# Attention in a fused layer: how queries and keys reach the row-tiled score products

**Trace summary.** How to read it: one execution, slowest core, us unless ns; L and a number is a source line. 1 busy time by engine, 2 the same in 40 slices (tenths; PEclk the granted TensorE clock), 3 DMA queues, 4 the chain that set the end, 5 groups by cost and what they waited for, 6 DMA issues and landing times.

```text
span 794.8 us, 14584 instructions
## 1 busy us (share of the span) xinstructions
PE 740.9 (93%) x4860; PEld 586.6 (74%) x4860; DVE 622.3 (78%) x1372; ACT 480.6 (60%) x949; POOL 371.1 (47%) x358
## 2 busy tenths in 40 slices
PE   5788888988698999999999999999999999999996
PEld 3566777766476787878877787877788788878785
DVE  3357777677687788989898987998787887978776
ACT  3577667665464567666666656565565656555653
POOL 5267777666768426697755636324022120202200
PEclk7799999998799999999999999999999999999999
DMA  6000000004010101010010101010110101011041
GB/s 187 1 2 2 2 3 2 2 2 160 3 54 1 54 1 54 0 53 37 17 53 0 53 0 55 1 54 1 54 54 1 53 2 54 0 53 53 0 127 34
DMA packets 15352, 26.63 MB, mean 34 GB/s; under 512 B 2368, under 2 KB 11584, under 8 KB 13120
## 3 DMA queue, kind: packets, MB, share of 16 engines
q1 hardware_dynamic: 15296, 25.91, 9.8%
HBM read 23.68 MB, written 2.23 MB: 33 GB/s over the span
## 4 chain that ended last, share of the span: by engine, by line
PE 73%; POOL 12%; ACT 6%; DVE 4%; issue 4%; DMA 0%; ACTq 0%; DVEq 0%; POOLq 0%
PE bank L637 58%; POOL PR L1346 3%; PE bank L518 2%; PE bank L476 2%; PE bank L442 2%; PE bank L449 1%; POOL ST L1351 1%; PE bank L492 1%; ACT PR L843 1%; PE bank L456 1%; DVE hlo L1225 1%; ACT ST L823 1%; POOL rows L1412 1%; DVE hf L1220 1%; PE bank L668 1%
## 5 line engine op out<-in xcount | busy, mean ns | idle before, releaser
L969 ACT ACTIVATE sa<-bank 128x512 f32<-128x512 f32 x256 | 152.6, 596 | 199.5 <-PE bank L637 195.5
L1220 DVE TENSOR_TENSOR hf<-bank,sa 128x512 f32<-128x512 f32 x256 | 176.2, 688 | 88.7 <-PE bank L637 64.2
L1225 DVE TENSOR_TENSOR hlo<-hf,hhi 128x512 fp32r<-128x512 f32 x256 | 182.3, 712 | 0.0
L942 ACT ACTIVATE hhi<-hf 128x512 fp32r<-128x512 f32 x256 | 159.8, 624 | 9.9 <-DVE hf L1220 9.3
L637 PE MATMUL bank<-xhi,W1hi 128*128 128x512 f32 x256 | 109.2, 427 | 12.0 <-POOL xlo L1486 10.3
L1346 POOL TENSOR_TENSOR PR<-PR,CAUS 128x512 f32<-128x512 f32 x64 | 88.3, 1401 | 47.5 <-ACT PR L843 47.5
L637 PE MATMUL bank<-hhi,W2hi 128*128 128x512 f32 x256 | 100.7, 393 | 1.0 <-DVE hlo L1225 1.0
L637 PE MATMUL bank<-xhi,W3hi 128*128 128x512 f32 x256 | 101.3, 396 | 0.2
L637 PE MATMUL bank<-xhi,W1lo 128*128 128x512 f32 x256 | 101.1, 395 | 0.0
L637 PE MATMUL bank<-xhi,W3lo 128*128 128x512 f32 x256 | 101.1, 395 | 0.0
L637 PE MATMUL bank<-xlo,W3hi 128*128 128x512 f32 x256 | 100.8, 394 | 0.0
(11 more groups left out here) (142 smaller groups left out, 1291.7 us busy)
## 6 DMA issues: line engine op xcount, KB each, us to landing
GB<-gate_rows SPq DMA_DIRECT2D x16, 1024.0 KB, 4.7
X<-x SPq DMA_DIRECT2D x8, 256.0 KB, 5.3
ST<-w SPq DMA_DIRECT2D x2, 1024.0 KB, 8.4
out<-X SPq DMA_DIRECT2D x8, 256.0 KB, 6.4
RP<-rope SPq DMA_DIRECT2D x1, 1024.0 KB, 5.5
gate_rows<-GS SPq DMA_DIRECT2D x16, 8.0 KB, 1.3
Wqkg<-wqkg SPq DMA_DIRECT2D x1, 192.0 KB, 3.6
ID<-ident SPq DMA_DIRECT2D x1, 64.0 KB, 2.6
```

Of the source, the lines that this page charges most:

```text
L942: nc.scalar.activation(hs[k % 4][0][:], hf[k % 2][:], ACT.Copy)\
L969: nc.scalar.activation(sa[k % 2][:], bank[k % 2][:], ACT.Silu)\
L1220: tt(hf[k % 2][:], bank[2 + k % 2][:], sa[k % 2][:], ALU.mult)\
L1225: tt(hs[k % 4][1][:], hf[k % 2][:], hs[k % 4][0][:].bitcast(F32), ALU.subtract)\
```

**Timings so far.**

| | before |
|---|---|
| median of 3 runs | 792.66 us |
| the profiled execution | 796.66 us, its span 794.8 us |
| first scores start | 39.58 us |
| scores of step 3 to scores of step 4 | 102.17 to 123.54 us |
| first product of the mixture | 209.30 us |
| busy in the span: TensorE, VectorE, ScalarE, GpSimd | 93%, 78%, 60%, 47% |

**Task.**

```python
def _L0_attn_a_ref(x, w_qkv, w_gated, w_proj, gn_weight, gn_bias):
    q, k, v = split(x @ w_qkv.T)                 # 16 heads of 8 channels
    q, k = _rope_xpos(q, k, Tx)                  # rotated and scaled by position
    scores = einsum('bhtd,bhsd->bhts', q, k) * HEAD_DIM ** (-0.5)
    scores = scores * mask[None]                 # causal, decays by gamma of the head
    y = einsum('bhts,bhsd->bhtd', scores, v)
    yn = group_norm(y)                           # over each head's channels and all tokens
    return (silu(x @ w_gated.T) * yn) @ w_proj.T

x = x + _L0_attn_a_ref(_layernorm(x), ...)
x = x + _L0_ffn_ref(_layernorm(x), ...)          # mixture of 4 experts, 2 chosen
x = x + _L0_attn_b_ref(_layernorm(x), ...)       # a diagonal state space layer
x = x + _L0_ffn_ref(_layernorm(x), ...)
```

**Modification.** Queries and keys are turned once, as whole 128 by 128 pieces, in halves of 256 tokens (`turn_qk`), and copied to `QKT`. A DMA writes each half to a scratch in DRAM, and four DMAs read it back, each to the first 8 of 32 partitions, into `ST`, of which there are now two, zeroed at the start. The scores read `ST` as plain float32: 8 rows of each 32 hold data. The high and low parts, their turns and their copies are gone. The uses of banks 6 and 7 are dealt out anew, and the turned queries for the state's product are read from `QKT`.

```diff
-            ST = alloc(att, "ST", [P, STACK])
-            QS = alloc(att, "QS", [P, NC, HG, P], F32R)
-            KS = alloc(att, "KS", [P, NC, HG, P], F32R)
+            ST = [alloc(att, f"ST{i}", [P, 2, HG, 2, HT]) for i in range(2)]
+            QKT = [alloc(att, f"QKT{i}", [P, 2, 2, HT]) for i in range(2)]
...
-            here = [("T", n + 2, 0), ("sq", n + 1, 0), ("sk", n + 1, 0), ("v", n + 1, 0),
-                    ("sq", n + 1, 1), ("sk", n + 1, 1), ("qk", n + 2, 0), ("gn", n - 1, 0),
-                    ("sq", n + 1, 2), ("g", n + 1, 0), ("sk", n + 1, 2), ("qk", n + 2, 1),
-                    ("sq", n + 1, 3), ("sk", n + 1, 3), ("proj", n - 1, 0), ("qt", n + 1, 0)]
+            here = [("T", n + 2, 0), ("qt", n + 1, 1), ("v", n + 1, 0), ("qk", n + 2, 0),
+                    ("gn", n - 1, 0), ("qk", n + 2, 1), ("g", n + 1, 0), ("qt", n + 2, 0),
+                    ("proj", n - 1, 0)]
...
+            def stack(m, half):
+                sp.wait_ge(qkT_ready, 2 * m + half + 1)
+                if m:
+                    sp.wait_ge(parts_in[(m - 1) % 2][half], 64 * ((m - 1) // 2 + 1))
+                sp.dma_start(parts[half].rearrange("h d t -> (h d) t"),
+                             QKT[m % 2][:, half].rearrange("p j t -> p (j t)")).then_inc(parts_out[half], 16)
+                sp.wait_ge(parts_out[half], 16 * (m + 1))
+                if m > 1:
+                    sp.wait_ge(sc_ready, 16 * (m - 2) + 8 * half + 8)
+                else:
+                    sp.wait_ge(st_zero, 2)
+                heads = parts[half].rearrange("(g i) d t -> i d g t", i=HG)
+                for i in range(HG):
+                    sp.dma_start(ST[m % 2][ROW * i:ROW * i + HD, half]
+                                 .rearrange("p g j t -> p g (j t)"), heads[i])\
+                        .then_inc(parts_in[m % 2][half], 16)
...
+            sp.wait_ge(sc_ready, 16 * (B - 1))
             sp.dma_start(W1raw, w1.rearrange("e d f -> d e f")).then_inc(w_in[0], 16)
...
+            def turn_qk(m, half):
+                ps = free_for(pe, "qt", m, half)
+                pe.wait_ge(qk_ready, 2 * m + half + 1)
+                for j in (0, 1):
+                    for i in range(NC // 2):
+                        c = NC // 2 * half + i
+                        mm = pe.transpose(ps[:, j * HT + i * P:j * HT + (i + 1) * P],
+                                          QK[m % 3][:, 1 - j, c, :], ID[:])
...
-                pe.wait_ge(sq_ready, k + 1)
-                pe.wait_ge(sk_ready, k + 1)
+                pe.wait_ge(parts_in[n % 2][c // 2], 64 * (n // 2 + 1))
...
-                        mm = pe.matmul(bank[i][:, hg * P:(hg + 1) * P], KS[rows_, c, hg, :],
-                                       QS[rows_, c, hg, :], start=True, stop=True)
+                        cs = slice(c % 2 * P, (c % 2 + 1) * P)
+                        mm = pe.matmul(bank[i][:, hg * P:(hg + 1) * P], ST[n % 2][rows_, c // 2, hg, 0, cs],
+                                       ST[n % 2][rows_, c // 2, hg, 1, cs], start=True, stop=True)
...
-            def high_part(m, half):
-            def copy_stack(side, m, c):
-            def low_half(m, half):
+            def copy_qk(m, half):
...
-            act.wait_ge(st_zero, 1)
             step(-2)
...
-            nc.gpsimd.memset(ST[:], 0.0).then_inc(st_zero, 1)
+            for v in ST:
+                nc.gpsimd.memset(v[:], 0.0).then_inc(st_zero, 1)
```

More of the change, by code:

```diff
@@ L48 @@
 ROW = 32
-STACK_BANK = {"sq": (0, 1, 0, 0), "sk": (1, 0, 1, 1)}
 BEHIND = 3
 LATE, PARTS = 16 * 4, 16 * 6
[L56 to L59, removed]
+HT = T // 2
+HEADS = P // HD
 def constants():
@@ L139, in build @@
         bank = [ctx.enter_context(nc.psum_tensor(f"bank{i}", [P, 512], F32)) for i in range(8)]
+        parts = nc.dram_tensor("parts", (2, HEADS, HD, T), F32, kind="Internal").ap()
         gate_rows = nc.dram_tensor("gate_rows", (2, P * NC * E), F32, kind="Internal").ap()
@@ L195, in build @@
             PR = alloc(att, "PR", [P, 8, HG, P])
-            qT = [alloc(att, f"qT{i}", [P, T]) for i in range(2)]
             SAME = alloc(att, "SAME", [P, P])
@@ L205, in build @@
             gs6, gmv, gst, gsm = group[:, 0:6], group[:, 6:8], group[:, 8:10], group[:, 10:15]
-        W1raw, W3raw = (ST[:, i * E * F:(i + 1) * E * F].rearrange("p (e f) -> p e f", e=E)
+        W1raw, W3raw = (ST[0][:, i].rearrange("p g j t -> p (g j t)").rearrange("p (e f) -> p e f", e=E)
                         for i in range(2))
@@ L249, in build @@
         a_ve, a_rs, a_xn = sem("a_variance"), sem("a_rstd"), sem("a_normed")
-        KINDS = {"T": 1, "qk": 1, "gn": 0, "v": 0, "g": 0, "qt": 1, "proj": 0}
-        made = {kind: sem(f"made_{kind}") for kind in ("T", "qk", "gn", "v", "g", "qt", "proj", "sq", "sk")}
+        KINDS = {"T": 0, "qk": 1, "gn": 0, "v": 0, "g": 0, "qt": 1, "proj": 0}
+        made = {kind: sem(f"made_{kind}") for kind in KINDS}
         rope_done, gn_read = sem("rope_done"), sem("gn_read")
[L254 to L257, removed]
+        xnT_ready, qk_ready, qkT_ready, v_ready, sg_ready = (
+            sem("xnT_ready"), sem("qk_ready"), sem("qkT_ready"), sem("v_ready"), sem("sg_ready"))
+        st_zero = sem("st_zero")
+        parts_out = [sem(f"parts_out{i}") for i in range(2)]
+        parts_in = [[sem(f"parts_in{p}{i}") for i in range(2)] for p in range(2)]
         sc_ready, sc_copied, p_dve, p_pool, pv_done = (
@@ L279, in build @@
         mix = {n: sem(f"m_{n}") for n in names}
[L281 to L292, removed]
         def bank_of(kind, c):
-            if kind in KINDS:
-                return bank[6 + KINDS[kind]]
-            return bank[6 + STACK_BANK[kind][c]]
+            return bank[6 + KINDS[kind]]
         def read_of(kind, m, c):
-            return {"T": (xnT_ready, m + 1), "v": (v_ready, 5 * m + 5), "qt": (qT_ready, m + 1),
+            return {"T": (xnT_ready, m + 1), "v": (v_ready, 5 * m + 5), "qt": (qkT_ready, 2 * m + c + 1),
                     "qk": (rope_done, 6 * m + 3 * c + 3),
-                    "g": (sg_ready, m + 1), "gn": (gn_read, m + 1), "proj": (x1_done, m + 1),
-                    "sq": (sq_ready, NC * m + c + 1), "sk": (sk_ready, NC * m + c + 1)}[kind]
+                    "g": (sg_ready, m + 1), "gn": (gn_read, m + 1), "proj": (x1_done, m + 1)}[kind]
         def fills(n):
-            here = [("T", n + 2, 0), ("sq", n + 1, 0), ("sk", n + 1, 0), ("v", n + 1, 0),
-                    ("sq", n + 1, 1), ("sk", n + 1, 1), ("qk", n + 2, 0), ("gn", n - 1, 0),
-                    ("sq", n + 1, 2), ("g", n + 1, 0), ("sk", n + 1, 2), ("qk", n + 2, 1),
-                    ("sq", n + 1, 3), ("sk", n + 1, 3), ("proj", n - 1, 0), ("qt", n + 1, 0)]
+            here = [("T", n + 2, 0), ("qt", n + 1, 1), ("v", n + 1, 0), ("qk", n + 2, 0),
+                    ("gn", n - 1, 0), ("qk", n + 2, 1), ("g", n + 1, 0), ("qt", n + 2, 0),
+                    ("proj", n - 1, 0)]
             return [f for f in here if 0 <= f[1] < B]
@@ L318, in build @@
             for fill in fills(n):
-                at = fill[0] if fill[0] in KINDS else None
-                side = KINDS[at] if at else STACK_BANK[fill[0]][fill[2]]
+                side = KINDS[fill[0]]
                 before[fill] = holder.get(side)
@@ L331, in ready_for @@
         def ready_for(eng, kind, m, c=0):
-            count = {"sq": NC * m + c, "sk": NC * m + c, "qk": 2 * m + c}.get(kind, m)
+            count = {"qt": 2 * m + c, "qk": 2 * m + c}.get(kind, m)
             eng.wait_ge(made[kind], count + 1)
@@ L384, in _ @@
             sp.dma_start(LOWER[:], lower).then_inc(ffn_in, 16)
-            sp.wait_ge(made["sq"], NC * B)
-            sp.wait_ge(made["sk"], NC * B)
+            def stack(m, half):
[14 more added lines that the diff above has]
+                        .then_inc(parts_in[m % 2][half], 16)
+            for m in range(B):
+                stack(m, 0)
+                stack(m, 1)
+            sp.wait_ge(sc_ready, 16 * (B - 1))
             sp.dma_start(W1raw, w1.rearrange("e d f -> d e f")).then_inc(w_in[0], 16)
@@ L458, in project_v @@
                 mm.then_inc(made["v"], 1)
[L460 to L465, removed]
-                mm.then_inc(made["qt"], 1)
[L468 to L478, removed]
+            def turn_qk(m, half):
[6 more added lines that the diff above has]
+                                          QK[m % 3][:, 1 - j, c, :], ID[:])
+                mm.then_inc(made["qt"], 1)
             def scores(n, c):
                 k = 4 * n + c
-                pe.wait_ge(sq_ready, k + 1)
-                pe.wait_ge(sk_ready, k + 1)
+                pe.wait_ge(parts_in[n % 2][c // 2], 64 * (n // 2 + 1))
                 if begun(k, 1):
@@ L511, in mix_v @@
                     pe.wait_ge(st_sb, 3 * n + c)
-                    pe.matmul(bank[4][:, cs], STsb[:, c - 1, :], qT[p][:, cs], start=True, stop=False,
+                    pe.wait_ge(qkT_ready, 2 * n + c // 2 + 1)
```

(53 more changed lines are left out.)

**Estimate beforehand.** The prediction took the stacked layout's turns and waits, not the DMA, to bind attention: five full steps save about 3.5 us each, first and seventh some 2 each (21 us), the start perhaps 3; together 24 us, giving 769 us, range 759 to 786.

**After the run.** The kernel now needs 3.0% less time.

The kernel after takes 770.35 us, the median of 4 runs (769.50 to 770.69), against 792.66 us: 22.3 us less, a ratio of 0.9703 with a 95% interval of 0.9679 to 0.9727.

A forecast was written before the change was run, and what follows sets the result against it.

The forecast's parts named there:

- the main mechanism: Attention steps before the mixture layers: removing stacked turns and their copies shortens the 21.37 us step to 17.8 us.
- the stacked layout binds the stage, and the DMAs do not matter: Attention steps: waits hop between TensorE, ScalarE and GpSimd through stacked turns; the scratch round trip should stay hidden.
- float32 row tiles overlap as the float32 column tiles of the value product do: Scores: if row tiles overlap like the value product's column tiles, scores grow by 0.45 us, 1.8 us a step.
- the other case: Scores: float32 row tiles do not overlap, 3.6 us a chunk, steps about 24 us, near 815 us; slower overall 0.11.
- a set of turns: TensorE: eight stacks of four turns removed at 0.63 us, 5.0 us a step; TensorE falls from 19.2 to about 16.6.
- VectorE as a floor of 16.6 us, steps of 17.8 us: Attention step: VectorE, untouched at 16.6 us, becomes the floor; with hand-overs between it and TensorE, 17.8 us.
- the start and the end steps: First scores, at 39.58 us, come perhaps 3 us earlier; the first and seventh steps save some 2 us each.
- the moved wait for the memset: Start: the 3.56 us memset no longer holds ScalarE, though its double delays the second batch; perhaps 3 us earlier.
- The last step and the mixture kept their length: Last attention step: hangs on loading and splitting the weights and keeps its length.

**Why the prediction was right.**

The forecast was 769 us, within 759 to 786, and 770.35 us were measured. The direction and the main mechanism were right; three sizes in the sum were off, and they nearly cancelled, so that it came within 1.4 us is partly luck.

**The main cause.** The gain comes from the stacked turns and copies that the change removes, more from the way they occupied two PSUM banks than from their work. With all of the removed work put back as dead work (work whose results nobody reads), and its bank hand-overs too, so that each group waits until ScalarE has copied the one before out of the bank, the changed kernel took 808.92 us; with the same work and no hand-overs 783.17 us; with neither, as it stands, 770.35 us. So on this route the hand-overs are worth 25.8 us (22.8 us by the two profiled executions) and the work 12.8 us, together 38.6 us. The remainder, 16.3 us (808.92 less 792.66), is put down to what the route costs: plain float32 scores, four more turns a step, a new order. Only one part of it was measured: leaving out half of the score products, which brings their instructions back to the old number, gave 7.5 us.

**That the stacked layout binds the stage, and the DMAs do not matter: right.** With the hand-overs put back the chain again runs through ScalarE's copies (0.60 us each), and steps are 22.94 us long, against 21.37 in the kernel before and 19.43 in the kernel after. In a step of the kernel before TensorE waited 1.6 us for readers of the two banks; in the kernel after no such wait is listed. The scratch is not on the chain, whose share of DMA is 0%: a read-back is issued nearly a step before its data is used (at 106.93 us for scores that start at 125.63).

**That float32 row tiles overlap as the float32 column tiles of the value product do: right.** The forecast had 1.05 us a chunk; 32 instructions took 1.10 us in place of 16 in 0.60 us. Untiled, float32 products of 128 columns take 0.23 us each (4 in 0.91 us in the kernel before), 3.6 us for sixteen; so the tiles overlap more than threefold. The Trainium skill, "TensorEngine Tiling (Array Packing)", Key Properties, says that different tiles can load weights and multiply in parallel; the trace agrees.

The price that the forecast gave to the other case was too low by its own terms: with 3.6 us a chunk TensorE would need 26.8 us a step (19.2 less 5.0, plus 0.6, plus four times 3.0), not 24 us, and by that estimate the kernel would take some 830 us, not 815.

**The step of the sum that was mis-sized: a set of turns.** The forecast charged 0.63 us for each of the eight sets, 5.0 us a step, and let TensorE fall to 16.6 us. That 0.63 us runs from the first start to the last end of a set on its own. In a full queue the next group starts before that end. In the kernel before, eight turns in a row stand in the chain with 1.02 us, 0.51 us a set:

```profile
168.28 1.02 PE bank L476 x8
```

TensorE's busy time says the same: it fell by 1.53 us although the scores added 2.0 and the four turns 0.4, so the eight sets had 3.9 us, 0.49 us each. So TensorE went to 17.59 us, not 16.6. Dead sets that wait for nothing and have work on both sides cost still less, 3.06 us a step for eight, 0.38 us each.

**The second mis-sized term: VectorE as a floor of 16.6 us, steps of 17.8 us.** Steps took 19.43 us, and the busiest engine was still TensorE. VectorE's own load rose to 17.18 us with unchanged instructions, since its sum of the rotation took 1.32 and 1.37 us in place of 0.95 and 0.69 us, and TensorE waits 0.77 and 1.05 us a step behind it. It is not that the sums met no mask of GpSimd before. VectorE, then GpSimd, in the kernel before:

```profile
114.59 0.95 DVE L1065 TENSOR_TENSOR QK<-t 128x512 f32<-128x512 f32 x1
...
119.86 0.69 DVE L1065 TENSOR_TENSOR QK<-t 128x512 f32<-128x512 f32 x1
```

```profile
113.70 2.97 POOL L1346 TENSOR_TENSOR PR<-PR,CAUS 128x512 f32<-128x512 f32 x2
119.89 3.04 POOL L1346 TENSOR_TENSOR PR<-PR,CAUS 128x512 f32<-128x512 f32 x2 [3.22 <-ACT PR L843]
```

The sum at 119.86 us started 0.03 us ahead of the masks and took its 0.69 us; the pair of masks took 3.04 us in place of 2.5. In the kernel after the sums start 0.45 to 0.50 us behind the first mask of a pair, and it is they that take twice as long. So what changed is the order of the two starts: the instruction that starts second waits, and in the kernel after that is the sum (the second mask of each pair then waits for the sum, 2.96 and 2.95 us a pair). With half of GpSimd's masks cut to two columns the sums took 0.73 and 0.69 us, the step 18.15 us, the kernel 760.52 us, 9.8 us less; by the traces the five full steps save 6.4 us and the last step 3.9, where the masks themselves had been in the chain. The Trainium skill, "SBUF — State Buffer", Who interferes with whom, says that a VectorE instruction with two SBUF inputs contends with a GpSimd instruction that reads SBUF, and that one with at most one SBUF input, outside of the modes that use two ports, does not. The trace agrees: the sum has both inputs in SBUF, while VectorE's masks, which read PSUM, took 1.27 to 1.29 us a pair beside GpSimd and without it.

**The third: the start and the end steps.** Forecast were 3 us at the start from the moved wait for the memset, and 2 us each for the first and the seventh step (steps 0 and 6, counted from 0); by the traces it was 6.8, 4.7 and 4.9 us. The wait was the wrong reason: moved alone, in the kernel before, it gave a ratio of 0.9999 (0.9973 to 1.0025). In the kernel after the first projection starts 2.7 us earlier (10.31 us in place of 13.00), but the doubled memset takes that back as a wait of 4.01 us for the second batch. The start is shorter since it was a line of hand-overs as well: first scores at 32.70 us, at 35.08 us with all dead work, at 40.43 us once the hand-overs are back. Of the 4.9 us in the seventh step, 1.6 us are TensorE at its lower clock in the trace of before (a value product of 1.76 in place of 1.08 us, a gate of 2.08 in place of 1.13 us), which the trace of after does not have there.

**Together:** the five full steps gave 9.7 us where 17.5 were forecast, the start and the ends 16.4 us where 7 were. The last step and the mixture kept their length, as forecast.

**What stays open.** The run with the hand-overs back also has the old order of two projections and the dead sets at other places, so a part of its 25.8 us can be theirs; how the remainder of 16.3 us divides was not measured. The starts are compared by single traces, in which the mean granted clock from 8 us to the first scores was 0.68 before, 0.59 after, 0.81 with all dead work and 0.74 with the hand-overs. The dead sets turn the identity, not data, so the work's share of 12.8 us is that of work which waits for no operands. Freeing the old turns from the split parts, in the kernel before, gave only 2.5 us (ratio 0.9960, 0.9938 to 0.9982), but VectorE's busy time rose there by 0.9 us a step, so these waits may be worth more. And the spread of the kernel before, 792.5 to 798.2 us, which the kernel after does not show, has no cause shown here: its executions of 797 us and more beside the experiments have a mean granted clock of 0.966 to 0.972, those under 793.6 us one of 0.972 to 0.979, and no run tells which follows from which.

**What to carry to other kernels.**

When a step of preparation is taken out, count the buffers it held as well as the time it took: here the hand-overs of two PSUM banks were worth about twice the work itself. For the cost of a short group on a pipelined engine take start to start in a full queue, not first start to last end. And after a change of timing look again at pairs of VectorE and GpSimd instructions that both read SBUF, and at which of the two starts first; on two engines that seem to have room they put 1.3 us into a step here.

**What the hardware showed that was not expected.**

- A product of one column on VectorE, 0.14 us elsewhere, took 1.07 us while GpSimd ran a mask of 512 columns, and ended with it: a small operation that starts second waits the large one out. Where VectorE's sum started 0.03 us ahead of the mask it took 0.69 us as when alone, and the masks were the ones to take longer (3.04 us a pair in place of 2.5).
- The load of one engine reached another through timing alone: eleven dead activations a step on ScalarE, whose results nobody reads, which is busy for 15.3 of 20.1 us even with them, made the step 0.7 us longer, in line with VectorE's longer busy time.
- In the seventh step of the kernel before TensorE fell to its lower clock (1.2 of 2.4 GHz) after a stretch in which it was busy for 1.80 of 3.00 us; the granted clock of the next 4 us is 0.57 on average:

```profile
174.00:177.00 3.00, 1.80 (x25) 1.60 (x26) 2.20 (x7) 2.09 (x4) 3.00 (x4) 1.00 0.00 0
177.00:181.00 4.00, 4.00 (x39) 2.35 (x39) 3.53 (x4) 0.60 (x1) 2.31 (x2) 0.57 0.00 0
```

Waits in a tuned pipeline can thus cost twice, once as waits and once as clock. The kernel before with its one wait moved shows the same (busy 1.79 of 3.00 us, then 0.57 over 4 us); no run isolated it.
